# Weight pieces in borrowed space, and a later V transpose, in a two-stream audio tower

**Profiler page.** One profiled execution on the slowest core, in us unless ns is written; L12 is line 12 of the kernel. 1 busy time (PEld: TensorE's weight loads), 2 busy tenths in 40 slices (PEclk: granted clock), 3 DMA queues, 4 the chain that ended last, 5 costly groups with the idle time before them and its releaser, 6 DMA issues. The chain is left out here.

```text
span 391.4 us, 4337 instructions; the slowest of 8 cores (386.9 to 391.4 us)
## 1 busy us (share of the span) xinstructions
PE 300.6 (77%) x1432; PEld 203.8 (52%) x1432; DVE 275.7 (70%) x452; ACT 236.7 (60%) x396; POOL 148.3 (38%) x172
## 2 busy tenths in 40 slices
...
DMA packets 6660, 31.11 MB, mean 79 GB/s; under 512 B 876, under 2 KB 1376, under 8 KB 3818
## 3 DMA queue, kind: packets, MB, share of 16 engines
...
...
## 5 line engine op out<-in xcount | busy, mean ns | idle before, releaser
L1269 POOL TENSOR_TENSOR sbuf<-sbuf 128x500 f32<-128x500 f32 x24 | 34.5, 1467 | 87.0 <-DVE sbuf L1040 54.5
L508 PE MATMUL bank<-bc,pick 96*128 96x250 bf16 x96 | 23.9, 347 | 51.8 <-DVE sbuf L1050 28.1
L1269 POOL TENSOR_TENSOR sbuf<-s1buf,sbuf 128x500 f32<-128x500 f32 x32 | 43.5, 1386 | 34.7 <-PE bank L545 30.3
L545 PE MATMUL bank<-ident,sbuf 128*125 128x128 f32 x224 | 41.8, 357 | 4.7 <-DVE sbuf L1050 4.6
L545 PEld LDWEIGHTS bank<-ident,sbuf 128*125 128x125 f32 x224 | 39.7, 269 | 7.2 <-DVE sbuf L1050 5.5
L508 PEld LDWEIGHTS bank<-bc,pick 96*128 96x128 bf16 x96 | 8.4, 113 | 64.4 <-DVE sbuf L1050 33.8
L1057 DVE TENSOR_TENSOR_SCAN sbuf<-bank,sbuf 128x1000 f32<-128x1000 f32 x16 | 35.7, 2233 | 1.6 <-POOL sbuf L1269 1.1
L1050 DVE TENSOR_TENSOR sbuf<-sbuf,bank 128x1000 f32<-128x1000 f32 x28 | 32.9, 1174 | 4.3 <-issue 4.1
L1316 POOL TENSOR_TENSOR tbuf<-tbuf 128x500 f16<-128x500 f32 x8 | 9.3, 1162 | 35.2 <-DVE tbuf L1194 35.2
L942 ACT ACTIVATE stage<-stage 128x2048 int16<-128x2048 int16 x8 | 19.9, 2490 | 0.1
L1057 DVE TENSOR_TENSOR_SCAN sbuf<-sbuf 128x1000 f32<-128x1000 f32 x8 | 18.5, 2316 | 0.6 <-POOL sbuf L1269 0.6
...
## 6 DMA issues: line engine op xcount, KB each, us to landing
...
```

The costliest lines, as they stand in the source:

```text
L508: last = mm(bank[n][:, k * SEQ:(k + 1) * SEQ], one_hot, bc[b][:, :], start=True, stop=True)
L545: last = mm(bank[YBANK][0:TK, col0:col0 + P], sx[b][slot + cc][:, k * SEQ + j * TK:k * SEQ + (j + 1) * TK], ident[:, :], is_transpose=True ...
L1269: G.tensor_tensor(sx[b][step % SLOTS].rearrange("p (s n) -> p s n", s=2), dtu[b][:, c, :].unsqueeze(1).to_broadcast([P, 2, SEQ]), bb[:, 2 ...
```

**Timings so far.**

- median of 3 runs: 392.6 us (391.87 to 392.82)
- the profiled execution: 393.52 us
- its span on the slowest core: 391.4 us (cores: 386.9 to 391.4)
- TensorE busy: 300.6 us, 77%
- VectorE busy: 275.7 us, 70%
- ScalarE busy: 236.7 us, 60%
- GpSimd busy: 148.3 us, 38%
- the 16 DMA engines: 31.11 MB, 79 GB/s over the span

**Task.**

```
h = tok(x)                                  # softmax(q k / sqrt(ch)) v over channels; x holds q, k and v
h = h + ssm(layernorm(h))                   # dt = softplus(..); state x = exp(A dt) x + dt B u, 16 states per channel; y = C x + D u
h = h + ffn(layernorm(h))                   # bitlinear: silu(x Wg) * (x Wu), then Wd
h = h + attn(layernorm(h))                  # layernorm, QKV, rotary K and V, column sums gate Q, output projection
h = h + lookup(layernorm(h))                # gelu(0.1 round(x W1^T / 0.1)) W2^T

def weight_quant(w):                        # gate, up and down, each 512 x 2048
    scale = 1.0 / jnp.clip(jnp.mean(jnp.abs(w)), 1e-05, None)
    return jnp.clip(jnp.round(w * scale), -1, 1) / scale
```

**Modification.** Weight pieces get seven places instead of four. Places 4 and 5 are the two 8 KB-per-partition halves of `w2_16` (the second lookup weight in bf16, written late), place 6 is the tile `down8` (the ternary down weights). The table SLOT_OF says which piece lands where: up pieces 0, 1 and 2 in places 4, 5 and 6, up piece 3 in place 0, down pieces 0, 1 and 2 in places 1, 2 and 3, and down piece 3 in place 4. The unused result of ScalarE's absolute values goes to `up8` for gate and up and to place 5 for down, instead of the first half of `w2_16`. The waits on the pieces follow from the table (`landed`). In the lists of steps, stream 1's V transpose (T_v.1) stands behind stream 0's weighted sum (T_h.0) on TensorE, stream 0's stands in between its softmax transposes, all gate pieces are issued before stream 1's x, the load of the attention's input weights (WI) comes before WL.3.2, and the rest of the lists is rewritten: among other things WA.0.3, WA.1.1, WA.1.3 and T_n.1.2 and T_n.1.3 stand ahead of VectorE's first scan, and X1.0 behind its last product SC.1.16. The number of steps is unchanged.

```diff
+SLOT_OF = ((0, 1, 2, 3), (4, 5, 6, 0), (1, 2, 3, 4), (0, 1, 0, 1), (0, 1, 0, 1))
...
     SP: """
-        T_in.0 WL.0.0 T_in.1 WL.0.1 WL.0.2 WL.0.3 WL.1.0 WL.1.1 WL.1.2 WL.1.3 WL.2.0 WL.2.1 WL.2.2 WL.2.3 WL.3.0 WL.3.1 WL.3.2 WL.3.3 TAB WL.4.0 WO WL.4.1
-        WL.4.2 WL.4.3 WI LOOKUP H.0.0 Y2.0.0 H.0.1 Y2.0.1 H.0.2 Y2.0.2 H.0.3 Y2.0.3 H.0.4 Y2.0.4 H.0.5 Y2.0.5 H.0.6 Y2.0.6 H.0.7 Y2.0.7 H.1.0 Y2.1.0 H.1.1
-        Y2.1.1 H.1.2 Y2.1.2 H.1.3 Y2.1.3 H.1.4 Y2.1.4 H.1.5 Y2.1.5 H.1.6 Y2.1.6 H.1.7 Y2.1.7 OUT.1.0 OUT.1.1 OUT.0.0 OUT.0.1
+        T_in.0 WL.0.0 WL.0.1 WL.0.2 WL.0.3 T_in.1 WL.1.0 WL.1.1 WL.1.2 WL.1.3 WL.2.0 WL.2.1 WL.2.2 WL.2.3 WL.3.0 WL.3.1 WI WL.3.2 TAB WL.3.3 WO WL.4.0 WL.4.1
+        WL.4.2 WL.4.3 LOOKUP H.0.0 Y2.0.0 H.0.1 Y2.0.1 H.0.2 Y2.0.2 H.0.3 Y2.0.3 H.0.4 Y2.0.4 H.0.5 Y2.0.5 H.0.6 Y2.0.6 H.0.7 Y2.0.7 H.1.0 Y2.1.0 H.1.1 Y2.1.1
+        H.1.2 Y2.1.2 H.1.3 Y2.1.3 H.1.4 Y2.1.4 H.1.5 Y2.1.5 H.1.6 Y2.1.6 H.1.7 Y2.1.7 OUT.1.0 OUT.1.1 OUT.0.0 OUT.0.1
         """,
     PE: """
-        T_s.0.0 T_s.0.1 T_v.0 T_s.0.2 T_s.0.3 T_v.1 T_e.0.0 T_e.0.1 T_e.0.2 T_e.0.3 T_h.0.0 T_h.0.1 T_s.1.0 T_s.1.1 F_z.0.0 F_z.0.1 F_p.0 F_b.0 F_d.0.0
-        F_d.0.1 WM.0 T_s.1.2 T_s.1.3 C.0.0 BB.0.0 BB.0.1 BB.0.2 BB.0.3 BB.0.4 C.0.1 C.0.2 T_e.1.0 BB.0.5 SUM.0.0 SUM.0.1 C.0.3 WM.1 BB.0.6 T_e.1.1 T_e.1.2
-        T_e.1.3 T_h.1.0 C.0.4 T_h.1.1 C.0.5 BB.0.7 SUM.0.2 SUM.0.3 F_z.1.0 F_z.1.1 F_b.1 F_p.1 SUM.0.4 SUM.0.5 C.0.6 SUM.0.6 F_d.1.0 F_d.1.1 C.0.7 C.0.8
-        SUM.0.7 BB.1.0 BB.1.1 BB.1.2 WM.2 C.0.9 BB.1.3 SUM.0.8 C.0.10 C.0.11 SUM.0.9 SUM.0.10 C.0.12 C.0.13 SUM.0.11 SUM.0.12 SUM.0.13 C.0.14 C.0.15 C.1.0
-        SUM.0.14 SUM.0.15 BB.1.4 C.1.1 SUM.1.0 BB.1.5 BB.1.6 A_t.0.0 C.1.2 SUM.1.1 BB.1.7 C.1.3 SUM.1.2 GU.0.0.0 A_t.0.1 C.1.4 SUM.1.3 GU.0.0.1 GU.0.0.2 C.1.5
...
+        T_s.0.0 T_s.0.1 T_s.0.2 T_s.0.3 T_e.0.0 T_e.0.1 T_v.0 T_e.0.2 T_e.0.3 T_h.0.0 T_h.0.1 T_v.1 T_s.1.0 T_s.1.1 F_z.0.0 F_z.0.1 WM.0 F_p.0 F_b.0 T_s.1.2
+        T_s.1.3 F_d.0.0 F_d.0.1 T_e.1.0 BB.0.0 BB.0.1 BB.0.2 BB.0.3 C.0.0 T_e.1.1 T_e.1.2 WM.1 T_e.1.3 BB.0.4 BB.0.5 C.0.1 SUM.0.0 BB.0.6 C.0.2 SUM.0.1
+        T_h.1.0 C.0.3 SUM.0.2 T_h.1.1 C.0.4 C.0.5 BB.0.7 SUM.0.3 SUM.0.4 F_z.1.0 F_z.1.1 F_p.1 F_d.1.0 F_b.1 F_d.1.1 C.0.6 SUM.0.5 C.0.7 SUM.0.6 BB.1.0 C.0.8
+        WM.2 SUM.0.7 SUM.0.8 C.0.9 BB.1.1 C.0.10 C.0.11 BB.1.2 SUM.0.9 SUM.0.10 C.0.12 SUM.0.11 SUM.0.12 C.0.13 BB.1.3 BB.1.4 C.0.14 SUM.0.13 C.0.15 SUM.0.14
+        C.1.0 SUM.0.15 BB.1.5 BB.1.6 BB.1.7 SUM.1.0 A_t.0.0 A_t.0.1 C.1.1 GU.0.0.0 C.1.2 SUM.1.1 SUM.1.2 C.1.3 GU.0.0.1 C.1.4 SUM.1.3 GU.0.0.2 GU.0.0.3
...
     ACT: """
-        T_s.0.0 T_s.0.1 T_v.0 T_s.0.2 T_s.0.3 T_v.1 T_e.0.0 T_e.0.1 T_e.0.2 T_e.0.3 WA.0.0 WA.0.2 T_h.0.0 T_h.0.1 F_z.0.0 F_z.0.1 T_s.1.0 F_p.0 T_s.1.1 F_b.0
-        F_d.0.0 F_d.0.1 F_e.0 WT.0.0 BB.0.0 E.0.0 WT.0.1 BB.0.1 E.0.1 E.0.2 E.0.3 T_s.1.2 BB.0.2 WT.0.2 E.0.4 E.0.5 BB.0.3 WT.0.3 T_s.1.3 E.0.6 E.0.7 BB.0.4
-        E.0.8 WA.1.0 WA.1.2 E.0.9 BB.0.5 E.0.10 T_e.1.0 T_e.1.1 T_e.1.2 T_e.1.3 E.0.11 E.0.12 WT.1.0 WT.1.1 T_h.1.0 T_h.1.1 WT.1.2 BB.0.6 WT.1.3 E.0.13 E.0.14
-        BB.0.7 F_z.1.0 F_z.1.1 E.0.15 E.0.16 E.0.17 F_p.1 UD.0 F_b.1 E.0.18 WA.2.0 WA.2.2 F_d.1.0 E.0.19 E.0.20 E.0.21 BB.1.0 BB.1.1 BB.1.2 E.0.22 E.0.23
...
+        T_s.0.0 T_s.0.1 T_s.0.2 T_s.0.3 T_e.0.0 T_e.0.1 T_v.0 T_e.0.2 T_e.0.3 T_h.0.0 T_h.0.1 WA.0.0 WA.0.2 T_v.1 F_z.0.0 F_z.0.1 WA.1.0 T_s.1.0 T_s.1.1 F_b.0
+        WT.0.0 F_p.0 T_s.1.2 T_s.1.3 F_d.0.0 F_d.0.1 F_e.0 BB.0.0 E.0.0 E.0.1 BB.0.1 BB.0.2 WA.1.2 T_e.1.0 T_e.1.1 E.0.2 E.0.3 E.0.4 BB.0.3 E.0.5 BB.0.4
+        T_e.1.2 BB.0.5 E.0.6 E.0.7 E.0.8 E.0.9 T_e.1.3 WT.0.1 E.0.10 WT.0.2 WT.0.3 E.0.11 E.0.12 T_h.1.0 WT.1.0 BB.0.6 T_h.1.1 E.0.13 WT.1.1 WA.2.0 BB.0.7
+        E.0.14 E.0.15 F_z.1.0 F_z.1.1 UD.0 F_p.1 F_d.1.0 E.0.16 E.0.17 F_d.1.1 F_b.1 WA.2.2 E.0.18 E.0.19 E.0.20 E.0.21 E.0.22 F_e.1 E.0.23 BB.1.0 E.0.24
...
     DVE: """
-        T_s.0.0 T_n.0.0 T_s.0.1 T_n.0.1 T_s.0.2 T_s.0.3 T_n.0.2 T_n.0.3 WA.0.1 T_l.0 T_ln.0 T_s.1.0 T_s.1.1 WA.0.3 T_n.1.0 T_n.1.1 F_b.0 WM.0 WT.0.0 WT.0.1
-        WT.0.2 F_e.0 F_f.0 WT.0.3 T_s.1.2 T_s.1.3 SC.0.0 SC.0.1 WA.1.1 T_n.1.2 SC.0.2 T_n.1.3 SC.0.3 WA.1.3 SC.0.4 WM.1 WT.1.0 WT.1.1 WT.1.2 WT.1.3 SC.0.5
-        T_l.1 T_ln.1 WA.2.1 SC.0.6 SC.0.7 WA.2.3 SC.0.8 F_b.1 SC.0.9 YQ.0.0 SC.0.10 SC.0.11 WM.2 WT.2.0 WT.2.1 SC.0.12 SC.0.13 WT.2.2 WT.2.3 F_e.1 SC.0.14
-        F_f.1 SC.0.15 SC.0.16 SC.1.0 SC.1.1 YQ.0.1 SC.1.2 A_la.0 A_l.0 SC.1.3 SC.1.4 SC.1.5 GU.0.0.0 SC.1.6 SC.1.7 GU.0.0.1 GU.0.0.2 GU.0.0.3 Gl.0.0 GU.0.1.0
-        SC.1.8 GU.0.1.1 GU.0.1.2 YQ.1.0 SC.1.9 SC.1.10 GU.0.1.3 SC.1.11 Gl.0.1 SC.1.12 SC.1.13 Dn.0.0 SC.1.14 SC.1.15 Dn.0.1 X1a.0 WN X1.0 SC.1.16 WF YQ.1.1
...
+        T_s.0.0 T_s.0.1 T_n.0.0 T_n.0.1 T_s.0.2 T_s.0.3 T_n.0.2 T_n.0.3 WA.0.1 WA.0.3 T_l.0 T_ln.0 T_s.1.0 T_s.1.1 WM.0 WT.0.0 T_n.1.0 T_n.1.1 WT.0.1 T_s.1.2
+        T_s.1.3 WT.0.2 WT.0.3 T_n.1.2 T_n.1.3 F_b.0 F_e.0 F_f.0 WA.1.1 WA.1.3 SC.0.0 SC.0.1 SC.0.2 SC.0.3 SC.0.4 WM.1 WT.1.0 WT.1.1 WT.1.2 SC.0.5 T_l.1 T_ln.1
+        SC.0.6 WA.2.1 WA.2.3 SC.0.7 SC.0.8 F_b.1 SC.0.9 WT.1.3 YQ.0.0 WM.2 SC.0.10 SC.0.11 F_e.1 WT.2.0 WT.2.1 WT.2.2 SC.0.12 SC.0.13 F_f.1 WT.2.3 SC.0.14
+        SC.0.15 SC.1.0 SC.0.16 SC.1.1 YQ.0.1 A_la.0 A_l.0 SC.1.2 SC.1.3 SC.1.4 SC.1.5 GU.0.0.0 GU.0.0.1 GU.0.0.2 GU.0.0.3 Gl.0.0 GU.0.1.0 GU.0.1.1 SC.1.6
+        SC.1.7 GU.0.1.2 SC.1.8 SC.1.9 YQ.1.0 GU.0.1.3 Gl.0.1 SC.1.10 SC.1.11 SC.1.12 SC.1.13 SC.1.14 Dn.0.0 SC.1.15 Dn.0.1 X1a.0 WN SC.1.16 X1.0 WF YQ.1.1
...
@@ -148,6 +149,15 @@
         w1_32 = [w_exact[:, b * 2048:b * 2048 + 1024].rearrange("p (k f) -> p k f", k=KC) for b in range(STREAMS)]
         w2_32 = [w_exact[:, b * 2048 + 1024:b * 2048 + 2048].rearrange("p (f n) -> p f n", f=2) for b in range(STREAMS)]
+        raw = [stage[:, n, :] for n in range(4)] + [w_exact[:, n * PIECE:(n + 1) * PIECE] for n in range(2)]
+        raw.append(down8[:, :, :].rearrange("p f n -> p (f n)").bitcast(fp32))
+        junk_w = [up8[:, :, :].rearrange("p k f -> p (k f)").bitcast(fp32)] * 2 + [w_exact[:, PIECE:2 * PIECE]]
+
+        def landed(m, i):
+
+            before = [slot for slots in SLOT_OF[:m] for slot in slots] + list(SLOT_OF[m][:i])
+            return 16 * (1 + before.count(SLOT_OF[m][i]))
+
         ident = sb("ident", [P, P])
         identb = sb("identb", [P, P], bf16)
         ones = sb("ones", [P, P])
@@ -243,8 +253,8 @@
         x_in = sem2("x_in")
         xv_in = [sem("xv_in"), x_in[1]]
         proj_in, bias_in, win_in, wout_in = (sem(n) for n in ("proj_in", "bias_in", "win_in", "wout_in"))
-        w_in_slot = [sem(f"w_in_slot{n}") for n in range(4)]
-        w_slot_free = [sem(f"w_slot_free{n}") for n in range(4)]
+        w_in_slot = [sem(f"w_in_slot{n}") for n in range(len(raw))]
+        w_slot_free = [sem(f"w_slot_free{n}") for n in range(len(raw))]
         setup_done, coef_done, decay_zero = sem("setup_done"), sem("coef_done"), sem("decay_zero")
         wsum_act, wsum_dve, wsum_ps, magic_dve, tern_act, w16_act, inexact_act, inexact_dve, flag_done = (
@@ -338,16 +348,16 @@
                     sp.dma_start(wdt[:, :], w_dt).then_inc(proj_in, 16)
                     sp.dma_start(col[:, :, :], cols).then_inc(proj_in, 16)
-            slot_uses = [0] * 4
+            slot_uses = [0] * len(raw)
             def load_piece(m, i):
-                slot = i if m < 3 else i % 2
+                slot = SLOT_OF[m][i]
                 if slot_uses[slot]:
                     sp.wait_ge(w_slot_free[slot], slot_uses[slot])
                 slot_uses[slot] += 1
                 src = (gate_t, up_t, down_t, w1_t, w2_t)[m]
-                sp.dma_start(stage[:, slot, :], src[:, i * PIECE:(i + 1) * PIECE]).then_inc(w_in_slot[slot], 16)
+                sp.dma_start(raw[slot], src[:, i * PIECE:(i + 1) * PIECE]).then_inc(w_in_slot[slot], 16)
             def load_win():
@@ -906,28 +916,25 @@
             def weight_abs(m, i):
-                act.wait_ge(w_in_slot[i], 16 * (m + 1))
+                act.wait_ge(w_in_slot[SLOT_OF[m][i]], landed(m, i))
                 done = seen["abs"] = seen.get("abs", 0) + 1
                 if done > 1:
                     act.wait_ge(wsum_act, done - 1)
-                A(w_exact[:, 0:PIECE], stage[:, i, :], ACT.Abs, accum_out=wsum[:, m, i:i + 1]).then_inc(wsum_act, 1)
+                A(junk_w[m], raw[SLOT_OF[m][i]], ACT.Abs, accum_out=wsum[:, m, i:i + 1]).then_inc(wsum_act, 1)
             def ternary(m, i):
                 take(magic_dve)
                 dst = tern8[m][:, :, :].rearrange("p a n -> p (a n)")[:, i * PIECE:(i + 1) * PIECE]
-                link(A(dst, stage[:, i, :], ACT.Sign, bias=magic[:, 1:2], saturate=False))
+                link(A(dst, raw[SLOT_OF[m][i]], ACT.Sign, bias=magic[:, 1:2], saturate=False))
                 after()
-                act.sem_inc(w_slot_free[i], 1)
+                act.sem_inc(w_slot_free[SLOT_OF[m][i]], 1)
                 act.sem_inc(tern_act, 1)
             def to_bf16(m, i):
-                slot = i % 2
-                if i < 2:
```

(23 more changed lines are left out.)

35 lines of the change are left out of this document (18 added, 17 removed).

**Effect.** Run time went up by 0.57%.

The changed kernel takes 395.77 us (median of 14 runs, lowest 393.21). The kernel before took 393.59 us on the same chips (median of 14 runs). The ratio of the times is 1.0057 [1.0032, 1.0081]: 0.6% slower. In a few executions the cores of one die run slower than the others (one took 421.77 us); the ratios leave these out. The profiled execution took 395.68 us, with a span of 393.9 us on core 3, the slowest.

A forecast was written before the change was run, and what follows sets the result against it. VectorE was taken to bound the kernel from 60 to 240.9 us, with TensorE's tail behind. The terms -6.5, -1 and +2 us sum to -5.5 us: 387 us forecast, range 382.5 to 391.5.

The forecast's parts named there:

- stream 0 would come about 2.8 us earlier: Softmax: without the 4.07 us wait of stream 1's V transposes for x, stream 0 comes about 2.8 us earlier.
- the second gate sum fits into VectorE's idle time: Around VectorE's first weight sum (2.29 us): idle times of 3.75 and 5.28 us have room for the second gate sum.
- the first scan would start at 60 to 62 us: Start of the scans: 6.5 us more work ahead, less 2.3 us gate sum and 2.8 us earlier start; 60.60 us before.
- the tail behind the scans is TensorE's and only reordered: Behind the scans: TensorE busy 86.25 of the last 91 us at clock 0.99, its work only reordered.
- the size of the work that leaves the scans: From the first scan on: 6.5 us less of VectorE's other work left, counted as -6.5 us of time.
- 2 us for a later first scan and new waits: Scans: +2 us of loss for a later first scan and new waits in the rewritten order.
- the tail passes on what the scans give: Behind the scans: a gain must come from scans that end earlier, and the tail passes it on.
- The wait that was to shrink: VectorE's wait of 2.27 us at 104.8 us, during the scans: booked as -1 us.
- The rival: ScalarE or TensorE's new interleaving sets the pace, freed VectorE work becomes waits, 2 us more at the tail: 394.5 us; no separate chance.

**Why the prediction was wrong.**

**The main cause.** The work that was moved ahead of the scans was gone from them, but around 90 us the rewritten lists made a stretch of waits that spent the gain again. The profile of the changed kernel shows it on its slowest core. GpSimd's products of stream 0 run on top of stream 1's layernorm on VectorE: two short 125x2 steps of VectorE take 1.04 and 1.07 us instead of 0.16, and the normalisation that feeds TensorE 2.63 us instead of 1.00 (3.4 us in all). TensorE has nothing to do for 3.68 us. Its granted clock, at 0.50 since 86.8 us, stays there up to 107.2 us, so its next eight products of 128x250 take 3.56 us instead of 1.88. The spread row of stream 0 (C.0.6) stands behind these and more of stream 1's products in the new list, so VectorE, which bounds this stage, stands idle for 3.74 us. Seven of eight cores ran at half clock there and ended at 388.7 to 393.9 us, four of them with the stretch; the one that did not ended at 379.7 us, 8.0 us below what it took before the change. One added wait, which holds GpSimd back until the normalisation is done, removed the stretch on all cores: seven of eight then ended at 380.2 to 385.4 us, and the kernel took 390.23 us, ratio to the kernel before 0.9868 [0.9764, 0.9972], where the change as it stood took 395.77 us, ratio 1.0057. Over the executions of each, 30 of 32 cores ended by 386.0 us with that wait and 17 of 112 without it.

In the kernel before, the two writes of the normalisation were stretched too, to 1.86 to 2.59 us on six of eight cores, and the clock was at 0.50 for 6.9 us on the slowest. But TensorE had sums of stream 0 to make up to that point and idled for at most 1.24 us, and the clock had risen again before the products. What the new lists added is the emptiness of TensorE at that point, the two stretched short steps, and the later place of C.0.6.

**Which link costs what.** The three links were tried apart. Moving only C.0.6 and its sum ahead of stream 1's later products took the 3.74 us wait away, with stretch and half clock left in: 392.99 us, ratio 0.9961 [0.9935, 0.9986]. Twelve transposes of no use in TensorE's idle time kept the clock up on four cores. Two of these had the stretched normalisation all the same and took 290.7 and 290.8 us from the transposes of stream 1's z to the end, against 293.2 and 295.7 us for the two cores whose products stayed at 3.56 us; the kernel as a whole did not get faster by it in a way that can be told from noise (393.54 us against 393.81 us for the kernel before). With GpSimd held back, the one core at half clock took 297.5 us from there, five of the six at full clock 290.9 to 291.4 us. So the clock, with what stands behind it, is the largest link, some 2 to 6 us of a core's span, and the stretch on VectorE matters mostly because it makes TensorE idle ahead of it. In four executions, with these lists or an edit or two in them (32 cores), all 21 cores with an idle time of 3.66 us or more had these products at 3.56 us, with spans of 386.7 to 394.5 us.

**What was right.** That stream 0 would come about 2.8 us earlier, since its softmax transposes no longer stand behind the other stream's V: its statistics started at 31.22 instead of 33.69 us, 2.5 us earlier. That the second gate sum fits into VectorE's idle time: it ran at 25.36 us. That the first scan would start at 60 to 62 us: 62.07. That the tail behind the scans is TensorE's and only reordered: from its first key/value product on it took 148.3 us, and 148.8 before. And the size of the work that leaves the scans: with each of VectorE's instructions counted at the smallest mean of its form over all cores and runs here, the work from the first scan to the last scan product is 176.0 us before and 167.2 us after. Of these 8.8 us 2.1 are the residual layernorm of stream 0, which went behind the last product, and 6.7 the rest, where the prediction had 6.5.

**The step that failed.** The prediction took 6.5 us of VectorE's work out of the scans and booked them as 6.5 us of time, with 2 us for a later first scan and new waits. It priced each instruction at its duration in the old profile. But here VectorE's durations changed with what GpSimd did at that moment, and TensorE's with its clock, and both changed with the lists. What VectorE's durations had above the smallest mean of their form, between 58 and 243 us, was 2.8 us on the slowest core before (1.0 to 3.8 over the cores) and 8.6 us after (3.3 to 8.6): 5.8 us of the work that had gone came back as stretch. The sum on this core, from the profiles: the first scan starts 1.5 us later (62.07 instead of 60.60 us), from there to the end of the last scan product VectorE is busy for 166.95 instead of 169.46 us, 2.5 us less, and idle for 11.0 instead of 10.8 us. So the last scan product ended at 239.98 instead of 240.82 us: 0.8 us gained where 5.5 were forecast. On the core that escaped VectorE was busy for 161.4 us and idle for 5.9, and the last product ended at 227.84 us. A second step failed with it, that the tail passes on what the scans give: from the end of the last scan product to the end of the kernel it took 153.9 us instead of 150.6, 3.3 us more, at the junction told below.

**The wait that was to shrink.** I booked 1 us of gain from a wait of 2.27 us at 104.8 us. Nothing in the change removes it; it is the same wait for C.0.6, and it grew to 3.74 us (to 5.16 us on three cores): in the new list the two steps that make stream 1's time step dt (F_d.1) stand ahead of C.0.6 as well, and they run at half clock. The list in the diff said so.

**The junction.** The first tail product starts at 245.59 instead of 242.57 us, since the residual layernorm of stream 0 is now behind the last scan product. The distance between the end of the last scan product and it grew from 1.75 to 5.6 us on the slowest core, and looked like the cause. Putting it back gave 396.72 us, ratio 1.0067 [1.0036, 1.0099]: nothing. The last scan product then ended later (239.7 to 243.5 us on the half-clock cores, 236.8 to 240.0 without the edit), the tail took 149.2 instead of 147.9 us as means over the cores, and together they took back what was won in between. On top of the earlier C.0.6 it added nothing either (393.53 us, ratio 0.9961 [0.9931, 0.9991]). It was not tried with GpSimd held back, where the scans end at 228.2 to 233.6 us on seven cores, against 234.9 to 241.5 in the kernel before.

**The borrowed space.** The new places alone, with the old lists, gave 396.03 us, ratio 1.0027 [0.9989, 1.0065]: no difference shown. The up pieces land some 40 us earlier, and VectorE adds them up at 66.30 us instead of 66.08. Their early landing is worth only what the lists make of it.

**The rival.** The prediction's other side was ScalarE, or TensorE's new interleaving, as the pace, with 394.5 us. The time is near 395.77, in part by luck: it was TensorE's order and it did turn freed work into waits, but not the expert products with scan sums that the prediction named; it was the input products of stream 1's scan, at one place and at half clock, where the prediction had looked only at the wait of 2.27 us. ScalarE was not the pace: with its list untouched, one wait on GpSimd brought seven cores to 380.2 to 385.4 us.

**What stays open.** The stretch does not explain every core, nor do the lists alone: with the old lists and the new places one core of eight had a stretched normalisation (2.84 us), products at 3.62 us and a wait of 4.00 us for C.0.6, and was the slowest with 395.2 us. After the change three cores had an unstretched normalisation and idle times of 1.19 to 1.30 us, and still ran at 0.50; one had 1.10 us and ran at 1.00; with GpSimd held back, one core with 1.30 us ran at 0.50 and was the slowest, in the execution of 392.57 us. Which cores those are is not settled by these runs. Nor was it tried to place the layernorm elsewhere in VectorE's list.
